# Fused AdaLN block: queries four chunks behind keys and values through a DRAM copy of their input, output projection as a constant row plus a small difference times per-batch weights

**Trace summary.** The page is one execution under the profiler, slowest core; times in us unless marked ns, Lnnn a source line. Parts: engine busy times, 40 slices in busy tenths (PEclk is TensorE's granted clock), DMA queues, the critical chain, the costliest instruction groups (busy, mean ns, idle before and its releaser), DMA issues.

```text
span 1192.5 us, 16713 instructions
## 1 busy us (share of the span) xinstructions
PE 1049.4 (88%) x4540; PEld 805.2 (68%) x4540; DVE 975.9 (82%) x1664; ACT 533.9 (45%) x815; POOL 541.6 (45%) x489
## 2 busy tenths in 40 slices
PE   6999998999999999999999999999999995476585
PEld 2568886777777777776777777777767773355354
DVE  6765447989898898989898988989898987989985
ACT  3254546454454536454453546354544533423320
POOL 0000001545445462645545463635455454666775
PEclk9999999999999999999999999999999997787797
DMA  9301021020120203020200203020201103010111
GB/s 335 129 7 36 31 79 53 19 88 18 37 69 18 79 25 116 18 88 18 76 29 26 79 18 114 26 79 18 88 18 46 60 23 91 27 53 18 53 53 45
DMA packets 34484, 68.58 MB, mean 58 GB/s; under 512 B 3161, under 2 KB 3161, under 8 KB 33949
## 3 DMA queue, kind: packets, MB, share of 16 engines
q1 hardware_dynamic: 34464, 68.36, 16.7%
HBM read 51.53 MB, written 16.82 MB: 57 GB/s over the span
## 4 chain that ended last, share of the span: by engine, by line
PE 32%; DVE 29%; issue 23%; ACT 8%; POOL 4%; DVEq 2%; DMA 1%; POOLq 0%; ACTq 0%; SPq 0%
PE qkv_ps L283 20%; PE o_ps L283 6%; DVE ltb L913 3%; PE ta_ps L295 2%; DVE h L961 2%; DVE h L954 2%; DVE xg L936 2%; DVE st6b L940 2%; DVE s L971 2%; POOL xg L708 2%; DVE amax L966 2%; DVE q_ring L906 2%; DVE ek L869 2%; DVE xg L852 2%; PE o_ps L338 1%
## 5 line engine op out<-in xcount | busy, mean ns | idle before, releaser
L283 PE MATMUL qkv_ps<-hu_hi,w_hi 128*128 128x512 f32 (+1 forms) x768 | 311.0, 405 | 27.7 <-DVE q_ring L884 14.4
L283 PE MATMUL qkv_ps<-hu_lo,w_hi 128*128 128x512 f32 (+1 forms) x768 | 301.4, 392 | 0.0
L283 PE MATMUL qkv_ps<-hu_hi,w_lo 128*128 128x512 f32 (+1 forms) x768 | 301.4, 392 | 0.0
L283 PEld LDWEIGHTS qkv_ps<-hu_hi,w_hi 128*128 128x128 f32 x768 | 145.4, 189 | 70.4 <-DVE q_ring L884 19.1
L283 PE MATMUL o_ps<-wd_hi,xd_hi 128*128 128x512 f32 x256 | 110.8, 433 | 70.7 <-DVE xd_lo L986 70.7
L283 PEld LDWEIGHTS qkv_ps<-hu_lo,w_hi 128*128 128x128 f32 x768 | 145.4, 189 | 31.8
L283 PEld LDWEIGHTS qkv_ps<-hu_hi,w_lo 128*128 128x128 f32 x768 | 145.6, 190 | 27.4
L708 POOL TENSOR_TENSOR xg<-xg,rows 128x512 f32<-128x512 f32 (+1 forms) x64 | 92.2, 1441 | 113.2 <-ACT xg L556 107.2
L734 POOL TENSOR_TENSOR xg<-xg,ysc 128x512 f32<-128x512 f32 (+1 forms) x64 | 90.7, 1418 | 105.4 <-DVE ysc L993 105.4
L701 POOL TENSOR_TENSOR ltb<-q_ring,ltb 128x512 f32<-128x512 f32 x48 | 67.3, 1401 | 129.5 <-DVE ltb L918 129.5
L283 PEld LDWEIGHTS o_ps<-wd_hi,xd_hi 128*128 128x128 f32 x256 | 51.9, 203 | 89.3 <-DVE xd_lo L986 43.6
(11 more groups left out here) (156 smaller groups left out, 2214.2 us busy)
## 6 DMA issues: line engine op xcount, KB each, us to landing
xg<-x SPq DMA_DIRECT2D x17, 1024.0 KB, 5.4
xb<-x SPq DMA_DIRECT2D x64, 256.0 KB, 2.8
out<-xg SPq DMA_DIRECT2D x64, 256.0 KB, 2.0
rows<-mod_rows SPq DMA_DIRECT2D x4, 1280.0 KB, 6.9
q_ring<-wmod SPq DMA_DIRECT2D x4, 1024.0 KB, 8.0
q_ring<-wk SPq DMA_DIRECT2D x1, 1024.0 KB, 9.9
xg<-wmod SPq DMA_DIRECT2D x1, 1024.0 KB, 12.1
q_ring<-wv SPq DMA_DIRECT2D x1, 1024.0 KB, 13.9
```

The costliest lines, as they stand in the source:

```text
L283: last = pe.matmul(psum, a, b, start=start and m == 0, stop=stop and m == len(parts) - 1)
```

**Old kernel.**

- median of 3 runs: 1194.56 us
- span of the profiled execution: 1192.5 us
- PE (matmul) busy: 1049.4 us, 88%, 4540 matmuls
- DVE busy: 975.9 us, 82%, 1664 instructions
- ACT busy: 533.9 us, 45%
- POOL busy: 541.6 us, 45%
- DMA: 68.58 MB, mean 58 GB/s, 16.7% of 16 engines
- chain that ended last: PE 32%, DVE 29%, issue 23%, ACT 8%, POOL 4%

**Computes.**

```python
# x: (4, 2048, 512) fp32; c: (4, 512)
sa, ca, ga, sb, cb, gb = split6(silu(c) @ Wmod)          # per batch; |ga|, |gb| at least 0.25
h   = layernorm(x) * (1 + ca) + sa
fmap = lambda t: elu(t) + 1
Q, K, value = fmap(h @ Wq + bq), fmap(h @ Wk + bk), h @ Wv + bv
KV, Ksum = sum_over_positions(K * value), sum_over_positions(K)     # need the whole batch
V = Q * KV / (Q * Ksum + 1e-6)
x = x + ga * gelu(V @ Wo + bo)
h = layernorm(x) * (1 + cb) + sb
# blocks of 32: scale = max|h|/7.5, rounded to a 6-bit grid, scaled back (weights too)
x = x + gb * (fp6(h) @ fp6(Wffn).T + ffn_bias)
```

**Patch.** Queries are computed four chunks after keys and values of the same chunk, and part B one chunk after the queries, five chunks behind part A. To have their input then, the high and low halves of h (1 MB each per chunk) are written to DRAM and read back. Part A of the fill is keys and values alone (96 matmuls). u is no longer formed: with delta = 1/(1 + Q*Ksum/eps), V = (KV/Ksum) * (1 - delta), so V @ Wo + bo is a constant row per batch minus delta times a per-batch weight diag(KV/Ksum) Wo. The high half of delta is what Exp writes, the second Newton instruction writes the low half, and the weights are scaled and split once per batch. Hardware loops are unrolled in Python and the rounds reordered; ysc is double buffered.

```diff
+    QLAG, BLAG = CB, CB + 1          # CB = 4 chunks in a batch
+    NIT = NCH + BLAG                 # NCH = 16
+    h_dram = nc.dram_tensor("h_spill", (NCH, 2, P, KB * CT), f32, kind="Internal").ap()
...
-        q_ring = sb("q_ring", [P, CB, KB, CT])
-        ysc = sb("ysc", [P, D])
+        hq_hi = sb("hq_hi", [P, KB, CT], f32r)
+        hq_lo = sb("hq_lo", [P, KB, CT], f32r)
+        xr = sb("xr", [P, KB, CT])
+        xb, ysc = misc[:, 0:2], misc[:, 2:4]
...
+            def spill(k):
+                s = h_slot(k)
+                sp.wait_ge(hlo_ok, KB * (k + 1))
+                sp.dma_start(h_dram[k, 0], hu_hi[:, s].rearrange(flat).bitcast(f32)).then_inc(h_st[k % 2], 16)
+                sp.dma_start(h_dram[k, 1], hu_lo[:, s].rearrange(flat).bitcast(f32)).then_inc(h_st[k % 2], 16)
+
+            def load_hq(k):
+                if not is_chunk(k):
+                    return
+                when(sp, q_mm, KB * k)
+                sp.wait_ge(h_st[k % 2], 32 * (k // 2 + 1))
+                sp.dma_start(hq_hi[:, :, :].rearrange(flat).bitcast(f32), h_dram[k, 0]).then_inc(hq_ld, 16)
+                sp.dma_start(hq_lo[:, :, :].rearrange(flat).bitcast(f32), h_dram[k, 1]).then_inc(hq_ld, 16)
...
+            def const_row(m):
+                pe.wait_ge(wplo_ok, KB * (m + 1))
+                when(pe, xlo_ok, TT * CB * m)
+                pe.wait_ge(mone_ok, 1)
+                for kb in range(KB):
+                    pe.matmul(tx_ps[:, :], mone[:, :], wp_hi[:, kb, :], start=kb == 0, stop=False)
+                    last = pe.matmul(tx_ps[:, :], mone[:, :], wp_lo[:, kb, :], start=False, stop=kb == KB - 1)
+                last.then_inc(c_mm, 1)
...
+            for j in range(BLAG, NIT):
+                q, b, ended = j - QLAG, j - BLAG, ends_batch(j)
+                attn(b, 0)
+                attn(b, 1)
+                ta(j, 2)
+                ta(j, 3)
+                attn(b, 2)
+                attn(b, 3)
+                kk(j, 0)
+                vv(j, 0)
+                qq(q, 0)
+                kk(j, 1)
...
+                ffn(b, 3)
+                if ended is not None:
+                    const_row(ended)
+                ta(j + 1, 0)
+                ta(j + 1, 1)
+                vv(j, 3)
...
-            def u_high(i, fb, n, u=None):
...
-                nc.scalar.activation(u_hi[:, fb, :], u, ACT.Identity,
-                                     scale=na[:, fb:fb + 1]).then_inc(uhi_ok, 1)
+            def delta_high(q, fb):
...
+                nc.scalar.activation(lt[:, fb % 2, :], xr[:, fb, :], ACT.Ln, bias=1.0, scale=-1.0).then_inc(ln_ok, 1)
...
+                nc.scalar.activation(d_hi[:, fb, :], lt[:, fb % 2, :], ACT.Exp, scale=-1.0).then_inc(dhi_ok, 1)
+
+            def weight_high(m, kb):
...
+                nc.scalar.activation(wp_hi[:, kb, :], wof[:, kb, :], ACT.Identity, scale=na[:, kb:kb + 1]).then_inc(wphi_ok, 1)
...
-            def u_of(i, c, fb, u=None):
...
-                nc.gpsimd.tensor_tensor(u, q_ring[:, c, fb, :], tb[:, fb % 2, :],
-                                        ALU.mult).then_inc(u_ok, 1)
...
-            def u_low(i, fb, u=None):
...
-                nc.vector.scalar_tensor_tensor(out=u_lo[:, fb, :], in0=u, scalar=na[:, fb:fb + 1],
-                                               in1=u_hi[:, fb, :].bitcast(f32), op0=ALU.mult,
-                                               op1=ALU.subtract).then_inc(ulo_ok, 1)
+            def newton_b(q, fb):
...
+                nc.vector.scalar_tensor_tensor(out=d_lo[:, fb, :], in0=xr[:, fb, :], scalar=1.0,
+                                               in1=d_hi[:, fb, :].bitcast(f32), op0=ALU.add,
+                                               op1=ALU.mult).then_inc(dlo_ok, 1)
+
+            def weight_low(m, kb):
+                dve.wait_ge(wphi_ok, KB * m + kb + 1)
+                nc.vector.scalar_tensor_tensor(out=wp_lo[:, kb, :], in0=wof[:, kb, :], scalar=na[:, kb:kb + 1],
+                                               in1=wp_hi[:, kb, :].bitcast(f32), op0=ALU.mult,
+                                               op1=ALU.subtract).then_inc(wplo_ok, 1)
```

More of the change, by code:

```diff
@@ L183, in adaln_block, with when, h_slot, is_chunk @@
         flat = "p k t -> p (k t)"
[L185 to L192, removed]
+        def when(eng, s, value):
+            if value > 0:
+                eng.wait_ge(s, value)
+        def h_slot(j):
+            return j % 2 if j <= QLAG else 0
+        def is_chunk(i):
+            return 0 <= i < NCH
@@ L218, in _ @@
[L218 to L225, removed]
@@ new lines, in _ @@
+            sp.dma_start(bo_b[:, :], bo.to_broadcast([P, D])).then_inc(bo_ld, 16)
+            sp.wait_ge(casa_ok, 1)
+            load_wmod(0)
+            sp.wait_ge(casa_ok, 2)
+            sp.dma_start(W_ROOM[Q_][:, :, :], w_v[Q_]).then_inc(w_ld[Q_], 16)
+            load_xa(1)
+            sp.wait_ge(w_lo_ok, K_ + 1)
+            sp.dma_start(g[:, :, :], wffn_v).then_inc(wffn_ld, 16)
+            sp.wait_ge(w_lo_ok, V_ + 1)
+            load_wmod(1)
+            spill(0)
+            sp.wait_ge(row_ok, 1)
@@ L243, in _ @@
+            load_wmod(2)
+            sp.wait_ge(w_lo_ok, Q_ + 1)
+            load_wmod(3)
+            load_xa(2)
+            spill(1)
+            sp.wait_ge(row_ok, 3)
+            sp.dma_start(wof[:, :, :], wo_v).then_inc(wo_ld, 16)
+            sp.wait_ge(bias_ok, 3)
+            sp.dma_start(ctmp[0:NB, :], bffn.to_broadcast([NB, D])).then_inc(bf_ld, 16)
+            load_xa(3)
+            load_xb(0, 0)
+            load_xb(0, 1)
+            spill(2)
+            load_hq(0)
             sp.wait_ge(rows_fin, 1)
@@ L244, in _ @@
             sp.dma_start(rows_dram, rows[0:NB, :, :]).then_inc(rows_st, 16)
-            with nc.sync.Fori(1, CB) as j:
-                load_xa(j)
+            load_xa(4)
+            spill(3)
             sp.wait_ge(rows_st, 16)
[L248 to L271, removed]
+            load_rows(0)
@@ new lines, in _ @@
+            load_xa(5)
+            spill(4)
+            load_hq(1)
+            for j in range(BLAG, NIT):
+                q, b = j - QLAG, j - BLAG
+                store(b - 1, 3)
+                if b % CB == 0 and b > 0:
+                    load_rows(b // CB)
+                load_xb(b, 2)
+                if j + 1 < NCH:
+                    load_xa(j + 1)
+                load_xb(b, 3)
+                if j < NCH:
+                    spill(j)
+                load_xb(b + 1, 0)
+                load_xb(b + 1, 1)
+                store(b, 0)
+                store(b, 1)
+                load_hq(q + 1)
+                store(b, 2)
@@ L473, in _ @@
-            pe.wait_ge(k_ok, KB * NCH)
-            pe.wait_ge(v_ok, KB * NCH)
-            pe.wait_ge(q_ok, KB * NCH)
-            pe.wait_ge(hlo_ok, KB * (NCH + 1))
-            def out(i, t):
-                if not (isinstance(i, int) and i == NCH - CB):
-                    pe.wait_ge(gelu_ok, TT * (i - 1) + t + 1)
-                attn_out(i, t, OUT_BANKS)
-            def ffn_(i, t):
-                pe.wait_ge(y_ok, START + TT * i + t - 1)
-                ffn(i, t)
-            for t in range(TT):
-                out(NCH - CB, t)
@@ L504, in _ @@
-            for t in range(1, TT):
-                transpose_x(NCH - 1, t)
-                ffn_(NCH - 1, t)
+            pe.wait_ge(silu_v, 3)
+            pe.wait_ge(wmod_ld[1], 16)
+            mod_row(o_ps[0], wof).then_inc(casa_ok, 1)
+            pe.wait_ge(ident_ok, 2)
+            ta(0, 0)
+            ta(0, 1)
+            row_to_columns(0)
+            pe.wait_ge(wmod_ld[0], 16)
+            mod_row(o_ps[1], xr).then_inc(casa_ok, 1)
+            ta(0, 2)
+            ta(0, 3)
+            row_to_columns(1)
@@ new lines, in _ @@
+            pe.wait_ge(w_lo_ok, K_ + 1)
+            kk(0, 0)
+            pe.wait_ge(sa_ok, 2)
+            shift_rows(K_)
+            pe.wait_ge(w_lo_ok, V_ + 1)
+            vv(0, 0)
+            shift_rows(V_)
+            shift_columns(K_)
+            shift_columns(V_)
+            kk(0, 1)
+            vv(0, 1)
+            late_row(0)
+            ta(1, 0)
+            ta(1, 1)
+            kk(0, 2)
+            vv(0, 2)
+            late_row(1)
+            ta(1, 2)
+            ta(1, 3)
@@ new lines, in _ @@
+            kk(0, 3)
+            vv(0, 3)
+            kk(1, 0)
+            vv(1, 0)
+            shift_rows(Q_)
+            kk(1, 1)
+            shift_columns(Q_)
+            vv(1, 1)
+            late_row(2)
+            ta(2, 0)
+            ta(2, 1)
+            kk(1, 2)
+            vv(1, 2)
+            late_row(3)
+            ta(2, 2)
+            ta(2, 3)
+            kk(1, 3)
+            vv(1, 3)
+            kk(2, 0)
+            vv(2, 0)
+            kk(2, 1)
+            vv(2, 1)
@@ new lines, in _ @@
+            ta(3, 0)
+            ta(3, 1)
+            kk(2, 2)
+            ffn_weight_columns(0)
+            ffn_weight_columns(1)
+            vv(2, 2)
+            ta(3, 2)
+            ta(3, 3)
```

(445 more changed lines are left out.)

1289 lines of the change are left out of this document (416 added, 873 removed).

**Estimate beforehand.** PE was taken to bound the fill and, nearly full, the mixed rounds, DVE the tail. Fill 190, mixed 694 and tail 229 make 1113 us; 7 for waits of a new order gives 1120, 1088 to 1162 in 8 of 10 cases.

**Effect.** Run time went up by 4.5%.

The changed kernel took 1248.23 us (median of 4 runs, 1246.88 to 1250.95) against 1194.76 us before: a ratio of 1.045, with a 95% interval of 1.0437 to 1.0464. It is 53 us slower.

A forecast was written before the change was run, and what follows sets the result against it.

The forecast's parts named there:

- The fill: Start of the kernel, PE-bound: about 198 us for four chunks now; five chunks without queries, one with, 190.
- The mixed rounds: Middle loop: 11 rounds, not 12, at 61 us of PE plus 1.5 of waits, three batch ends of 2: 694 us.
- The tail: End, DVE-bound: four rounds with queries at 47 us, 5 for new weights, a last part B round at 36: 229.
- the 50 us a chunk: Old tail: a chunk takes 50 us, with DVE busy 38.7 of 40 us and PE only 24.7.
- DVE and POOL work removed: DVE loses four low halves of u per chunk, 4.5 us in the loop, 4 x 1.19 in the tail; POOL its multiplies.
- The round trip through DRAM: Spill adds 64 MB; 2 MB in and 2 MB out per 65 us round fit free DMA, so counted as nothing.
- The way to a slower kernel: Reload late behind stores in one in-order DMA queue: 8 us lost in each of 16 rounds, about 1248 us; slower 0.05.

**Why the prediction was wrong.**

The main cause of the slower kernel is the tail. The change takes the queries of the last four chunks out of the fill and puts them beside part B of the last chunks, in an order and with a single PSUM bank that tie the two together. The order makes a ring: FFN of a tile (PE), query block (PE), three elu steps (ACT), q and then the low half of the next tile (DVE), next FFN, 12.3 us a turn. The single bank makes each query block wait until DVE has read the one before. The tail, four chunks, had taken 205 us before, with DVE busy 174 of them; it now has five rounds and takes 328 us, and no engine is near full in it. With the query blocks ahead of the FFN and on four banks, the same instructions took 208 instead of 280 us in the four rounds that hold them, and the whole kernel 1177.4 us instead of 1248.2, which is 0.9865 of the time before. The order alone left the kernel at 1246.0 us and the banks alone at 1234.0 (one run each): both ties have to go. In sum, the tail lost 123 us: 72 by the two ties in its four rounds with queries, most of the rest by the fifth round of 48; one mixed round fewer gave back 63 and the fill 4.

- **The fill**, forecast at 190 us against 198 before. It took 190 us, as forecast, but had taken 194 before, so the gain was 4 us and not 8.
- **The mixed rounds**, forecast as 11 rounds of 61 us of PE plus 1.5 us of waits, with 2 us for each of three batch ends, 694 us: the number of rounds was right, the length wrong. They took 731 us; a plain round took 65.6 to 65.9 us, the length of before (64.8 to 65.8). The failed step is that less DVE work would shrink PE's waits from some 4.5 us to 1.5. It was not read from any row. DVE's busy time between 300 and 900 us did fall, from 524 to 459 us (before, then changed), but PE waited 45 us there, for DVE's low halves and for q, where it had waited 38: the place in the order counts, not the sum of work. Taking 32 matmuls (6.9 us of PE) out of each round shortened it by 2.05 us only; adding 3.0 us of DVE work lengthened it by 2.05. A batch end cost 4.9 us (70.6 against 65.7), not 2, but only two of the three fell in this stage.
- **The tail**, forecast as four rounds with queries of 47 us, 5 us for new weights and a last round of 36 us, 229 us: wrong by 99 us, and this turned the sign. The failed step is to take the 50 us a chunk over from the old tail, where DVE was full, and to correct it by DVE instructions removed and added (4.8 us off, 3.0 us on, which is 48.2; 47 was taken). That sum holds only while the order keeps DVE full. The old tail ran the attention of the next chunk, on four banks of their own, between the FFN tiles of this one. Its FFN tiles were no closer than the new ones (they started 13.7, 13.7 and 7.2 us apart, now 12.3, 12.6 and 8.3), but from the last tile of a chunk to the first of the next it took 12 to 14 us, now 33 to 40: query blocks have the place between the tiles, and the attention stands by itself ahead of them. No run put that overlap back. The four rounds with queries took 280 us, 70 each, and with both ties gone still 208, 52 each, about what an old chunk took (51); 193 was forecast for the four. The whole stage then took 254 us, 25 more than forecast: the last round, part B alone, is 46 to 48 us and not 36. In the changed kernel no engine was busy more than 29 of its 48 us; why it takes so long was not taken apart.
- **DVE and POOL work removed**: the direction was right and the size low. The low halves were put at 4.5 to 4.8 us of DVE a chunk, some 73 us in all; DVE's busy time fell by 111 us over the span, POOL's by 118. Where the rest came from was not taken apart. Neither a plain mixed round (65.7 us) nor the tail got shorter for it.
- **The round trip through DRAM**, counted as nothing: right. With 15 of 16 stores and reloads left out the kernel took 1251.7 us against 1248.2.
- **The way to a slower kernel**, a late reload that costs 8 us in each of 16 rounds, gave 1248 us, which is the time measured. That is chance. No wait in the trace is put down to the reload, and the loss sits in five rounds of the tail and not in sixteen.

**What to carry to other kernels.**

When work is moved to another stage, price the stage by the chain it will follow there, not by the busy sum of the engine that was full before: write down, for one tile, what each engine does before it may do the next, and look for a loop through two streams that share no data. A stage in which no engine is near full (here PE 68%, DVE 57%, at a granted clock of 0.79) is a reason to look for one. Here both the order on every engine and the number of buffers had to allow it before it opened: of the 280 us of the four rounds the banks alone saved 19, the order alone 3, both 72. When one change gives little, ask whether the wait has gone or has only moved.

**What the runs showed of the hardware.**

PE's own busy time is no constant of the work. The same 666 matmuls took 191 us of PE in the four late rounds of the changed kernel (granted clock 0.79) and 164 us with the better order and four banks (0.90), so 27 of the 72 us saved are shorter busy time, which goes with the clock. In one of these rounds a block of twelve fp32r matmuls of 512 columns took 2.7 us in the attention, where PE had been running without a gap (granted clock 1.00, 2.4 GHz), and 5.5 us in the FFN tile that came after 4.5 us of waiting (0.50, 1.2 GHz); the other blocks behind a wait lay between, from 4.3 us on. Writing and reading 4 MB more per round, at 113 GB/s mean between 300 and 900 us instead of 52, cost nothing measurable: with 15 of 16 stores and reloads left out the rounds kept their length within 1.8 us and the mean matmul within 0.2 ns (384.3 against 384.5).
